# Rotary queries and keys by feature in place of by token, and a table load moved in a queue

### What does this kernel compute?

```python
qkv = x @ qkv_w.T + qkv_b                      # x: (16, 256, 256), 16 heads of 16
q, k, v = ...                                  # by head
q = q * cos + _rotate_half(q) * sin            # rotary positions
k = k * cos + _rotate_half(k) * sin
attn = softmax(einsum('abhqd,abhkd->abhqk', q, k) * hd ** -0.5)
out = einsum('abhqk,bhkd->abhqd', attn, v) @ proj_w.T + proj_b
```

### What does the change do?

The product for queries and keys takes the weights as the stationary operand and the tokens as the moving one, one product for each kind (Q, K) and each 128 features, so its result has features on the partitions. The turns on TensorE (`turn`) are gone. The tables of cosine and sine are spread on VectorE and turned once at the start, on TensorE; the bias is loaded by feature, in 16 small transfers. The rotation exchanges halves of the partitions. ScalarE takes the high part from SBUF, GpSimd the low part. Apart from that, `cross_tables_in()` moves behind the maxima's rows in the step of block NB-2.

```diff
-    pipe = Pipeline(-2, 2, 2, NB + 1, [("MT1", 1, -1), ("QK0", 0, 2), ("QK1", 1, 2), ("V", 0, 2), ("MT0", 1, 0),
-                                       ("QT", 0, 2), ("KT", 1, 2)])
+    pipe = Pipeline(-2, 2, 2, NB + 1, [("MT1", 1, -1), ("Q", 0, 2), ("K", 1, 2), ("V", 0, 2), ("MT0", 1, 0)])
...
         def _(sp):
+            for tile, src in ((cos_t[:], a["cos"].rearrange("(t p) q d -> p t q d", p=P)),
+                              (sin_t[:], a["sin"].rearrange("(t p) q d -> p t q d", p=P)),
+                              (ident[:], a["ident"])):
+                sp.dma_start(tile, src).then_inc(tables_in, 16)
             sp.dma_start(w_raw[:], a["qkvT"].rearrange("(c p) n -> p c n", p=P)).then_inc(weights_in, 16)
             sp.dma_start(xT[0][:], xT_dram[:, :, 0:N]).then_inc(xT_in[0], 16)
...
+            qk_b_dram = a["qkv_b"][0:2 * D].rearrange("(o s d) -> d s o", s=HALF, d=HD)
+            for d in range(HD):
+                sp.dma_start(qk_b[HALF * d:HALF * (d + 1)].rearrange("p q c -> p (q c)"), qk_b_dram[d],
+                             allow_slow_non_contiguous=True).then_inc(bias_step, 16)
+            sp.dma_start(v_b[:], spread("qkv_b", 2 * D, 3 * D)).then_inc(bias_step, 16)
...
-                if s.n == NB - 2:
-                    cross_tables_in()
...
                 if s.inside():
                     maxima_in(i, "MT0", 0, s)
+                if s.n == NB - 2:
+                    cross_tables_in()
                 if p.inside():
-                    sp.wait_ge(read[BANK["QT"]], use(i, "QT"))
+                    sp.wait_ge(lo_done, 2 * p.n + 1)
...
-            def qk(i, tile, b):
-                name = f"QK{tile}"
+            def qk(i, kind, b):
+
+                name = "QK"[kind]
                 fill(i, name)
-                if tile == 0:
+                if kind == 0:
                     pe.wait_ge(x_hi, b.n + 1)
                     pe.wait_ge(x_lo, b.n + 1)
-                product(pe, ps_g[BANK[name]][:, :], lambda l, c: x_hl[:, l, c, tile * P:(tile + 1) * P],
-                        lambda r, c: w_qkv[:, r, c, 0:2 * D]).then_inc(full[BANK[name]], 1)
+                for o in range(KC):
+                    at = kind * D + o * P
+                    last = product(pe, ps_g[BANK[name]][:, o * N:(o + 1) * N], lambda l, c: w_qkv[:, l, c, at:at + P],
+                                   lambda r, c: x_hl[:, r, c, :])
+                last.then_inc(full[BANK[name]], 1)
...
-                    if n == 11 and p.inside():
-                        fill(i, "QT")
-                        pe.wait_ge(roped, TT * p.n + TT)
-                        turn(i, "QT", lambda o, m: t1[:, m, o * P:(o + 1) * P])
-                    if n == 13 and p.inside():
-                        fill(i, "KT")
-                        turn(i, "KT", lambda o, m: t1[:, m, D + o * P:D + (o + 1) * P])
...
+            def hi_of(b, kind):
+
+                act.wait_ge(roped, 4 * b.n + 2 * kind + 2)
+                if b.n >= 1:
+                    act.wait_ge((q_out, k_out)[kind][(b - 1).par], 16 * SLOTS * ((b - 1).n // 2 + 1))
+                act.copy((q_hl, k_hl)[kind][:, 0], t1[:, kind]).then_inc(hi_done, 1)
...
+                    if n == 7 and p.inside():
+                        hi_of(p, 0)
                     if n == 12 and p.inside():
...
+                        hi_of(p, 1)
...
+            HALVES = ((slice(0, SIDE), slice(SIDE, P)), (slice(SIDE, P), slice(0, SIDE)))
+
+            def rope(i, kind, b):
+                bank = fetch(i, "QK"[kind]).rearrange("p (c t) -> p c t", c=KC)
                 if b.n >= 1:
...
+                    dve.wait_ge(lo_done, 2 * (b.n - 1) + kind + 1)
...
+                dve.tensor_tensor(t1[:, kind], bank, spread_over(cosT[:, kind]), ALU.mult)
+                for to, frm in HALVES:
+                    last = dve.tensor_tensor(t2[to, kind], bank[frm], spread_over(sinT[frm, kind]), ALU.mult)
+                last.then_inc(read[BANK["QK"[kind]]], 1)
...
+                    for kind, hl in enumerate((q_hl, k_hl)):
+                        name = "QK"[kind]
+                        pool.wait_ge(read[BANK[name]], use(i, name))
+                        pool.tensor_tensor(t1[:, kind], t1[:, kind], t2[:, kind], ALU.add).then_inc(roped, 1)
+                        pool.wait_ge(roped, 4 * p.n + 2 * kind + 1)
...
+                        pool.tensor_tensor(t1[:, kind], t1[:, kind], roped_b[:, kind], ALU.add).then_inc(roped, 1)
+                        pool.wait_ge(hi_done, 2 * p.n + kind + 1)
+                        pool.tensor_tensor(hl[:, 1], t1[:, kind], hl[:, 0].bitcast(F32), ALU.subtract).then_inc(lo_done, 1)
```

More of the change, by code:

```diff
@@ L199, in self_attention @@
         sin_t = sb("sin_t", [TT, 2, HD])
[L200 to L203, removed]
+        qk_b = sb("qk_b", [2, KC])
+        cosT = in_space(2048, 2 * N).rearrange("p (q t) -> p q t", q=2)
+        sinT = in_space(2560, 2 * N).rearrange("p (q t) -> p q t", q=2)
+        roped_b = sb("roped_b", [2, KC, N])
+        t1, t2 = (in_space(at, 2 * KC * N).rearrange("p (q c t) -> p q c t", q=2, c=KC) for at in (0, 1024))
         v_b = sb("v_b", [D])
@@ L217, in self_attention @@
         plain = [probs[:, n] for n in range(len(RAW) + 1)]
+        cos_e, sin_e = (probs[:, len(plain) + n].rearrange("p t (q x) -> p t q x", q=2) for n in range(2))
         o_sb = [in_space(bridge.OLD + p * GROUPS * N, GROUPS * N).rearrange("p (g n) -> p g n", g=GROUPS) for p in range(2)]
@@ L241, in self_attention @@
         xT_in = [sem(f"xT_in{p}") for p in range(2)]
+        TABLES = 3 * 16
+        EXPANDED, TURNED, TABLES_SET = TABLES + 1, TABLES + 3, TABLES + 5
+        BIASES = 16 * (1 + HD)
         x_hi = sem("x_hi")
@@ L245, in self_attention @@
         read = [sem(f"read{g}") for g in range(2)]
-        rope_b = sem("rope_b")
         roped = sem("roped")
-        q_hi = sem("q_hi")
-        k_hi = sem("k_hi")
+        hi_done = sem("qk_hi")
+        lo_done = sem("qk_lo")
         q_out = [sem(f"q_out{p}") for p in range(2)]
@@ L431, in step @@
                     parts_out(p, 0, q_hl, (0, 1, 0), q_out)
-                    sp.wait_ge(read[BANK["KT"]], use(i, "KT"))
+                    sp.wait_ge(lo_done, 2 * p.n + 2)
                     parts_out(p, 1, k_hl, (0, 0, 1), k_out)
@@ L445, in fill @@
                     pe.wait_ge(read[BANK[name]], before)
[L447 to L452, removed]
             def scores(s, t, n):
@@ L547, in fold, with tables @@
                 last.then_inc(bridge.fold_full, 1)
+            def tables():
+                pe.wait_ge(tables_in, EXPANDED)
+                for out, wide in zip(ps_t, (cos_e, sin_e)):
+                    for q in range(2):
+                        for tile in range(TT):
+                            last = pe.transpose(out[:, q * N + tile * P:q * N + (tile + 1) * P], wide[:, tile, q, :], ident[:, :])
+                    last.then_inc(tables_in, 1)
+            tables()
             pe.wait_ge(weights_lo, 1)
-            pe.wait_ge(tables_in, 5 * 16)
             def step(i):
@@ L605, in _ @@
             act.copy(w_qkv[:, 0, :, 2 * D:3 * D], w_raw[:, :, 2 * D:3 * D]).then_inc(weights_hi, 1)
-            def hi_of(i, name, dst, done):
-                act.wait_ge(full[BANK[name]], use(i, name))
-                act.copy(dst[:, 0], ps_g[BANK[name]].rearrange("p (c t) -> p c t", c=KC)).then_inc(done, 1)
+            def hi_of(b, kind):
[3 more added lines that the diff above has]
+                act.copy((q_hl, k_hl)[kind][:, 0], t1[:, kind]).then_inc(hi_done, 1)
             def group_out(b, g):
@@ L696, in _ @@
             x_parts(Step(0, 0), None)
+            for n, (out, bank) in enumerate(((cosT, ps_t[0]), (sinT, ps_t[1]))):
+                act.wait_ge(tables_in, TURNED)
+                act.copy(out, bank.rearrange("p (q t) -> p q t", q=2)).then_inc(tables_in, 1)
             act.wait_ge(rows_zero, 1)
@@ L703, in _ @@
         def _(dve):
+            dve.wait_ge(tables_in, TABLES)
+            for tile in range(TT):
+                for wide, thin, d, at in ((cos_e, cos_t, slice(0, HD), slice(0, HD)),
+                                          (sin_e, sin_t, slice(0, HD // 2), slice(HD // 2, HD)),
+                                          (sin_e, sin_t, slice(HD // 2, HD), slice(0, HD // 2))):
+                    last = dve.tensor_copy(wide[:, tile].rearrange("p q (d s) -> p q d s", s=HALF)[:, :, at],
+                                           thin[:, tile, :, d].unsqueeze(3).broadcast_to([P, 2, d.stop - d.start, HALF]))
+            last.then_inc(tables_in, 1)
             dve.wait_ge(weights_hi, KC + 1)
@@ L710, in _ @@
                               ALU.subtract).then_inc(weights_lo, 1)
[L711 to L741, removed]
             def cleared():
@@ L756, in fetch, with spread_over, bias @@
                 return ps_g[BANK[name]]
[L758 to L766, removed]
-                if b.n >= 1:
-                    dve.wait_ge(roped, TT * b.n)
```

(37 more changed lines are left out.)

### What did one profiled run look like?

How to read it: one execution, slowest core, us unless ns; L and a number is a source line. 1 busy time by engine, 2 the same in 40 slices (tenths; PEclk the granted TensorE clock), 3 DMA queues, 4 the chain that set the end, 5 groups by cost and what they waited for, 6 DMA issues and landing times. The chain is left out here.

```text
span 915.8 us, 19359 instructions
## 1 busy us (share of the span) xinstructions
PE 794.2 (87%) x6006; PEld 647.2 (71%) x6007; DVE 627.2 (68%) x1469; ACT 466.1 (51%) x1100; POOL 407.2 (44%) x424
## 2 busy tenths in 40 slices
PE   2689999999999585899999986999979999999992
PEld 2466666666666343788888984788769999888872
DVE  5467888878888341566776766866538777747776
ACT  2126677777777381456555552245325545422344
POOL 5343443543442003677777730377720000067783
PEclk9678999999999698899999998999999999999996
DMA  8765888888887986466666433367635545434544
GB/s 246 232 178 177 253 257 270 242 264 270 255 264 222 283 247 101 88 140 145 148 147 139 117 115 115 135 195 250 216 118 173 172 155 169 149 97 135 159 133 137
DMA packets 195539, 167.36 MB, mean 183 GB/s; under 512 B 82768, under 2 KB 180432, under 8 KB 191824
## 3 DMA queue, kind: packets, MB, share of 16 engines
q1 hardware_dynamic: 178832, 139.22, 53.3%
q0 software_dynamic: 6144, 16.79, 5.7%
q10 hardware_dynamic: 10496, 10.49, 3.4%
HBM read 86.10 MB, written 75.89 MB: 177 GB/s over the span
## 5 line engine op out<-in xcount | busy, mean ns | idle before, releaser
L785 DVE TENSOR_REDUCE neg_m<-ps_s 128x2 f32<-128x512 f32 x256 | 161.7, 683 | 35.1 <-PE ps_s L475 34.9
L642 ACT ACTIVATE probs<-ps_t 128x512 f32<-128x512 f32 x256 | 144.1, 601 | 63.2 <-PE ps_t L481 58.9
L2221 POOL DMA_INDIRECT w_gu<-expert_outputs,pos x64 | 65.5, 1023 | 152.0 <-DMA expert_outputs<-low 133.3
L475 PE MATMUL ps_s<-k_stack,q_stack 48*128 48x256 f32 x512 | 106.7, 324 | 22.7 <-issue 8.8
L475 PEld LDWEIGHTS ps_s<-k_stack,q_stack 48*128 48x128 f32 x512 | 73.6, 196 | 70.1 <-issue 52.4
L111 PE MATMUL ps_f<-w_cross,w_sgu 128*128 128x512 f32 x504 | 122.4, 392 | 0.6 <-issue 0.6
L481 PE MATMUL ps_t<-q_stack,k_stack 49*128 49x256 f32 x512 | 107.6, 324 | 2.3 <-ACT probs L642 2.3
L111 PEld LDWEIGHTS ps_f<-w_cross,w_sgu 128*128 128x128 f32 x504 | 92.0, 188 | 18.8 <-issue 0.7
L827 POOL TENSOR_TENSOR w_dn<-w_dn 128x512 f32<-128x512 f32 x32 | 41.6, 1300 | 128.6 <-DVE w_dn L721 128.6
L111 PE MATMUL ps_g<-w_qkv,x_hl 128*128 128x512 f32 (+1 forms) x384 | 87.6, 375 | 12.0 <-DVE w_qkv L709 11.2
L2210 POOL DMA_INDIRECT expert_rows<-x_all,pos x64 | 67.5, 1055 | 38.0 <-issue 19.2
(11 more groups left out here) (219 smaller groups left out, 1707.4 us busy)
## 6 DMA issues: line engine op xcount, KB each, us to landing
q_stack<-stacks SPq DMA_DIRECT2D x16, 896.0 KB, 5.6
k_stack<-stacks SPq DMA_DIRECT2D x16, 896.0 KB, 8.5
stacks<-q_hl SPq DMA_DIRECT2D x48, 256.0 KB, 2.7
stacks<-k_hl SPq DMA_DIRECT2D x48, 256.0 KB, 3.2
expert_rows<-no_rows ACTq DMA_DIRECT2D x16, 640.0 KB, 5.9
low<-expert_rows SPq DMA_DIRECT2D x79, 128.0 KB, 2.1
expert_outputs<-low SPq DMA_DIRECT2D x79, 128.0 KB, 1.7
x2T_parts<-x_hl SPq DMA_DIRECT2D x32, 256.0 KB, 2.3
```

The lines of the kernel that those rows point to most:

```text
L475: by_query = pe.matmul(ps_s[(H * s.n + n) % SCORES][:, k * N:(k + 1) * N], q[q_rows, slab, k * P:(k + 1) * P], kk[q_rows, slab, :], start= ...
L642: act.activation(probs[:, n % RING], ps_t[n % 2].rearrange("p (t q) -> p t q", t=TT), ACT.Exp).then_inc(exp_done, 1)
L785: dve.tensor_reduce(neg_m[c][:, :, row], ps_s[(H * s.n + n) % SCORES].rearrange("p (t k) -> p t k", t=TT), AX.X, ALU.max, negate=True).the ...
L2221: pool.indirect_dma_start(out=moved[t][:, k, :], out_offset=None, in_=ys, in_offset=bass.IndirectOffsetOnAxis(ap=pos[:, k, t:t + 1], axis= ...
```

### How long did it take before?

| | |
|---|---|
| time, median of 3 runs | 921.17 us (913.04 to 924.26) |
| the profiled execution, its time | 917.67 us |
| the profiled execution, its span | 915.8 us |
| TensorE, busy in the span | 794.2 us (87%) |
| VectorE | 627.2 us (68%) |
| ScalarE | 466.1 us (51%) |
| GpSimd | 407.2 us (44%) |

### What was expected?

TensorE was taken to set the pace in steady self-attention, busy 151.52 of 160 us. Gains of 17 and 9 us less 3 at the start made 23 us off 921.17: 898 us, range 884 to 916.

### Did it help?

New time over old: 1.0249, so slower.

| | before | changed |
|---|---|---|
| time, median | 919.85 us | 942.85 us (939.5 to 943.39) |
| ratio | | 1.0249, interval 1.021 to 1.0287: slower |
| span of the profiled execution | 915.8 us | 937.6 us |

The turns are gone from TensorE, and its product costs what it was priced at, as the groups by shape of the changed kernel from 160 to 280 us show (busy us, mean ns | idle before); they answer to the earlier trace rows, and no group for turns stands among them.

A forecast was written before the change was run, and what follows sets the result against it.

The forecast's parts named there:

- the turns that leave TensorE: Steady self-attention: eight turns of queries and keys a step leave TensorE, net some 1.2 us a step, about 17 us over 14 steps.
- the moved tables: End of self-attention: maxima's rows issued before the five tables close most of TensorE's 8.67 us gap; 9 us net gain.
- the start: First blocks: sixteen bias loads ahead of block two's input, and GpSimd's low parts of x after the keys'; 3 us lost.
- VectorE gains nothing much: Steady steps: two subtractions go to GpSimd while the rotation's halves get twice as long; no separate time counted.
- a longer chain over GpSimd: Steady steps: six GpSimd passes a step instead of four might help hold the scores back; no separate size given.
- its way to the other side: Every step: longer GpSimd chain or VectorE rotation bursts delay scores beyond what turns give; about 930 us, slower 0.05.
- The order on GpSimd: At the start: GpSimd takes the low parts of x after those of the keys; part of the 3 us loss.
- The bias loads: At the start: sixteen tiny loads precede the second block's input in SyncE's queue; part of the 3 us loss.
- the half clock: After the gap ending self-attention: TensorE runs at half clock for 10 us, worth up to 5 us.

### Why was the prediction wrong?

The main cause is the place of VectorE's longer rotation, not its sum. With the same passes merely put between the maxima the kernel took 917.53 us in place of 942.85.

The prediction, 898 us, took 17 us off for the turns that leave TensorE and 9 for the moved tables, put 3 on for the start, and set VectorE at nothing. Between the blocks 2 and 13, where eleven steady steps lie, the changed kernel lost 16.0 us: 8.5 by longer steps at full clock, 7.5 in four steps of lower clock.

- *The turns.* That they leave TensorE was right, and 1.2 us a step was near. Outside the rotations, where the turns and VectorE's two subtractions stood, the step shrank by 0.96 us, and with a rotation as short as before's (the sine in one pass, the halves not exchanged) it took 16.37 us against 17.43 (not 17.1, as the prediction read). How much of this is the subtractions' was not tried: TensorE's waits for the maxima that it turns, 0.37 us a step before, went too.
- *VectorE.* This step failed: "VectorE gains nothing much", with the two subtractions that leave set against the sine passes that grow. It compared sums over a step, and by its busy time (132.30 of 160 us) VectorE seemed to have room. But the subtractions left a part of the step in which VectorE waited for TensorE anyway (0.97 and 0.80 us), while the sine passes grew where TensorE waits for VectorE. There are three score banks: the scores of head 5 need the maximum of head 2, which stands behind the queries' rotation, and the keys' product comes after the scores of head 5. So each rotation's length, from 1.26 to 2.13 us, adds to the step whole, twice a step: 1.74 us, against 0.96 gained. TensorE, which by the prediction set the pace, waited 17.5 us in the eleven steps for maxima ahead of its scores, before not once; with the passes spread this wait was gone. The prediction had this, together with a longer chain over GpSimd, as its way to the other side and gave it a chance of 0.05, without working its length out: twice as long, as it said, on passes of 0.41 us would have been 0.8 us a rotation. The chain over GpSimd did not make the steps longer: its six passes a step stayed in the kernel that took 917.53 us.
- *The clock.* It was in no term of the steady steps. The changed kernel lost 7.5 us to it in four of eleven steps at a granted clock under 1.00; before lost none there. In one of these steps TensorE was busy 1.24 of 2 us at full clock, from 207 to 209 us, and the next two stretches of 2 us were granted 0.64 and 0.51. But at the same place of the step ahead of it (188.78 to 190.78 us) it was busy the same 1.24 us, and the clock stayed at 1.00; before, it was 1.52 us at that place. All three variants with the new product have steps of lower clock among the eleven too, and the kernel before with only the tables moved has none, so it goes with the new layout as a whole; which part of it, and what picks the steps, stays open. The Trainium skill, "TensorE: Matmul & The Clock Gate", section "A second HAM failure mode: psum-queue depth-cycling", tells of a kernel in which short idle times of TensorE between groups of matmuls that cycle through PSUM banks made the clock go to and fro between its two levels. This trace agrees as to the clock's going to and fro, but no run here shows idle time as its cause: with the sine passes spread TensorE is busy 15.8 of 16.6 us, the share of before (16.5 of 17.4), and three of eleven steps still fell.
- *The start.* 3 us were set against 14.6 measured by the time the maxima of block 2 are copied. The order on GpSimd, named in passing, is 5.75 us of them: with the low parts of x and of the folded weights ahead of the keys' the kernel took 937.46 us. The bias loads, also named, made block 1's input late (24.46 us against 17.42), but GpSimd came to it only at 31.18. The tables ahead of the weights show as weights that reached ScalarE at 7.07 us in place of 5.06, and TensorE's first product of the weights at 13.22 in place of 11.18. Spreading the sine passes gave 4.2 us by block 2. The rest was not taken apart, nor were the new order and the spread passes put together.
- *The tables.* 9 us were forecast and 7.7 us came back in the changed kernel between the blocks 13 and 15. Alone, in the kernel before, the move was worth about 3 us (917.2 against 920.81): the gap of 8.67 us became waits of 0.93 and 4.56 us, and the half clock, for which the prediction counted up to 5 us, only came a step later. The changed kernel waited 3.29 us there and had TensorE busy 24.5 us in these two steps, where the kernel before with only the tables moved had it busy 27.6 (granted clock 0.89 and 0.81). Which part of the new layout does this was not tried.

### What carries over to other kernels?

A pass added to an engine costs by where it stands, not by the engine's busy share. Here a ring of three banks ties TensorE to VectorE, and the ring had no slack left, so a longer burst of VectorE ahead of a maximum went on the path whole, though VectorE idled elsewhere in the same step. Break such a burst up between the steps of the ring; here that turned a loss of 2.5% into a gain of 0.3% with the same instructions (both kernels have the moved tables, which alone gave 0.3%). In an engine that takes its work in order, put what the next block needs ahead of what waits for another engine.

### What did the runs show of the hardware?

A pass over 64 partitions and 512 elements took VectorE 688 ns, as long as one over 128 partitions (692 ns), and one over 128 partitions and 256 elements 414 ns. With half the partitions and twice the elements, each of the sine's two passes took 1.66 times as long for the same work.

The two passes that exchange the partition halves also lost the overlap with their neighbours. The cosine pass, the two sine passes and the maximum behind them start 0.71 us after one another in the changed kernel (175.96, 176.67 and, two passes on, 178.09), passes over all partitions 0.60 us (128.65, 129.25 and 129.85 with the sine in one pass), though each lasts 0.69. The Trainium skill, "VectorE: DVE Perf Modes", section "Two Vector instructions with no wait between them", states, as a model, that an instruction is held until every earlier one of VectorE has finished when its input starts in another group of 32 partitions than the last read from the same memory did, or its output than the last write. The trace agrees, at 0.11 us for each of these three starts. As an estimate from these starts, 0.33 us is the lost overlap of the 0.87 us by which a rotation grew, from its first pass to the next maximum (1.26 to 2.13 us); the rest is the longer passes.
